# DLRM tower with a cross network on one core: `x_still` in three slots and lookups two chunks ahead

## The chip, the cores and the metric

The kernel runs on one core of a Trainium2 chip. Its time is the device time of one execution in microseconds (us), the median of several. The engines are TensorE (PE in the profile; PEld are its weight loads), VectorE (DVE), ScalarE (ACT), GpSimd (POOL) and SyncE (SP, its queue SPq), which issues nearly all DMAs.

## The reference

For 512 samples, 32 table rows of 16 numbers are looked up (one per field). On them runs a compressed interaction network of three layers, and on its sums and 16 dense features a small MLP:

```python
e = stack([tbl_f[ids[:, f]] for f in range(32)], axis=1)      # (512, 32, 16)
x0 = h = e
for i in range(3):
    z = (x0[:, :, None, :] * h[:, None, :, :]).reshape(B, F * G, E)
    y = relu(einsum('oc,bce->boe', W[i], z) + b[i])            # 128 outputs
    x_keep, h = (y[:, :64], y[:, 64:]) if i != 2 else (y, y)
    xs.append(x_keep)
z = sum(concatenate(xs, axis=1), axis=2)                       # (512, 256)
h = concatenate([z, dense_ctx], axis=1)
h = relu(h @ W_top1 + b_top1); h = relu(h @ W_top2 + b_top2)
y = h @ W_top3
```

## The kernel before

**Chunks.** The 512 samples are 16 chunks of 32 samples, each 512 columns wide (sample by embedding lane). The 32 x 32 or 32 x 64 products of a column are made as 128-partition tiles: `x_rot` holds, for each of three slots (`SLOTS`), 16 tiles of the chunk's rows, each shifted by one row against the partitions; a tile is multiplied with `x_still` (layer 0) or with h (layers 1 and 2), and the product goes to TensorE with its weights. Layer 0 needs 5 tiles (two groups of two and a single one), layers 1 and 2 need 16 each, in 8 groups of 2. The profile's buffer `side` holds several PSUM tiles.

**A chunk's way in.** GpSimd looks up 8 times 128 rows into `emb` (`look_up`, L386, indirect DMAs); SyncE stores them three times over with six copies in a DRAM `scratch` (`store`, L300), and when all three DMAs have landed loads from it `x_still` in four DMAs (`load_still`, L306) and `x_rot` in two (`load`, L310): tiles 0 to 5 (1.5 MB, signalled on `s_x[k][0]`) and 6 to 15 (2.5 MB, `s_x[k][1]`). `x_still` has one buffer. ScalarE copies it to PSUM as `x_near` (`bring_near`, L595), VectorE multiplies three tiles with it and writes the last product back over `x_still` (L460), where TensorE reads it (L680). So the load of the next `x_still` waits until TensorE has used that product: `sp.wait_ge(s_used[-1], ...)`.

**A step.** Step s holds layer 1 of chunk s, layer 0 of chunk s + 1 and layer 2 of chunk s - 1 (in the code: layers 0, -1 and 1). Each of their groups is of one of three kinds (`KINDS`): P, where TensorE multiplies in fp32 in four passes (L704); S and D, where the product and its weights are split into a high and a low part and TensorE makes six faster passes (L714 to L716). For S the product is made by VectorE in SBUF (`rough`), rounded by ScalarE (`high_S`, L587) and subtracted by GpSimd (`low_S`, L396); for D the product is in PSUM and VectorE subtracts. TensorE takes groups in the order of `USE`.

**GpSimd's order.** At the start: chunks 0, 1 and 2, each a `number_rows` and 8 lookups. Then in step s: `number_rows(s + 3)`, four subtractions of layer 1, 8 lookups of chunk s + 3, three subtractions of layer 2.

**ScalarE's order in step 1.** Round groups 0, 2 and 3, `bring_near` of chunk 2, hand on h of chunk 0 to layer 2 (`hand_on(0, 1)`), keep two sums, round groups 4, 5 and 6, and so on. It issues no DMA.

**The first chunk.** SyncE stores chunk 0 in three DMAs, waits for them, then issues `x_rot` tiles 0 and 1 (512 KB), the four `x_still`, tiles 2 to 4 (768 KB), 5 to 7 (768 KB) and 8 to 15 (2 MB), without a wait between. TensorE runs unused matmuls (`keep_warm`) before and after layer 0 of chunk 0.

Of the kernel before, what the change touches and what calls it, by code (L numbers as in the profile page):

```python
# [32 lines left out]
ALU = mybir.AluOpType  # L33
# [3 lines left out]
P = 128  # L37
# [112 lines left out]
def dlrm_tower(nc, ids, tables, dense, w0a, w0b, w_plain, w_split, cin_bias,  # L150
               top1, top1d, top2, bias2, top3, scratch, out):
    with ExitStack() as ctx:
# [10 lines left out]
        base_sb = ids_sb[:, B // Q:]  # L163
        rows_sb = sb("rows_sb", [P, SLOTS, JC], I32)
        emb = sb("emb", [P, SLOTS, JC, E])
        x_still = sb("x_still", [P, C])
        x_rot = sb("x_rot", [P, SLOTS, T, C])
        prod = sb("prod", [P, RING["P"], GT, C])
        rough = sb("rough", [P, RING["rough S"], GT, C])
# [42 lines left out]
        s_rows = sem("s_rows")  # L212
        s_gather = [sem(f"s_gather{k}") for k in range(SLOTS)]
        s_store = sem("s_store")
        s_start = [sem("s_start0"), sem("s_start1")]

        s_x = [[sem(f"s_x{a}{b}") for b in range(2)] for a in range(SLOTS)]
# [48 lines left out]

        def loads(i, k):

            return 16 * ((Q + 1) * (i + 1) - Q * (k == 0))

        def stored(c):

# [7 lines left out]
        def blocks(c, first, apart, times, parts):  # L280

            v = scratch[c, HALF * first:HALF * first + 1, :]
            return bass.AP(v.tensor, v.offset, [[C // Q, parts], [HALF * apart * C, times], [1, C // Q]])

        @block.sync
        def _(sp):
            sp.dma_start(ids_sb[:, :], ids).then_inc(s_ids, 16)
            sp.dma_start(w0_sb[:, :, :], w0a).then_inc(s_w0, 16)
            sp.dma_start(w0t_sb[:, :, :], w0b).then_inc(s_w0, 16)
            sp.dma_start(cb_sb[:, :], cin_bias).then_inc(s_cb, 16)  # L290
            sp.dma_start(w_stage, w_split).then_inc(s_stage, 16)
            sp.dma_start(wp_sb[:, :, :, :], w_plain).then_inc(s_wp, 16)

            def store(c, i, k):

                sp.wait_ge(s_gather[k], 16 * JC * (i + 1))
                rows = emb[:, k, :, :].rearrange("p (a j) e -> p a (j e)", a=1)
                for part, first, times in ((slice(0, P), 0, 3), (slice(0, G), 5, 2), (slice(G, P), 2, 1)):
                    n = part.stop - part.start
                    sp.dma_start(blocks(c, first, 3, times, n),  # L300
                                 rows[part, :, :].to_broadcast([n, times, JC * E])).then_inc(s_store, 16)

            def load_still(c, done):

                for q in range(Q):
                    sp.dma_start(x_still[F * q:F * q + F, :], scratch[c, STILL[q]:STILL[q] + F, :]).then_inc(done, 16)  # L306

            def load(c, k, t0, t1, done):

                sp.dma_start(x_rot[:, k, t0:t1, :].rearrange("p t n -> p (t n)"),  # L310
                             windows(c, t0, t1 - t0)).then_inc(done, 16)

            def fetch(c, k):

                sp.wait_ge(s_store, stored(c))

                sp.wait_ge(s_made[1], made(c - SLOTS, 1, PART // GT - 1))
                load(c, k, 0, PART, s_x[k][0])

                sp.wait_ge(s_used[-1], NG0 * c)  # L320
                load_still(c, s_x[k][0])
                sp.wait_ge(s_made[1], made(c - SLOTS, 1, NG - 1))
                load(c, k, PART, T, s_x[k][1])

            store(0, 0, 0)

            sp.wait_ge(s_store, stored(0))
            load(0, 0, 0, GT, s_start[0])
            load_still(0, s_start[0])  # L330
            load(0, 0, GT, T0 + 1, s_start[1])
            load(0, 0, T0 + 1, PART_0, s_x[0][0])
            load(0, 0, PART_0, T, s_x[0][1])

            store(1, 0, 1)

            sp.wait_ge(s_store, stored(1))
            load(1, 1, 0, PART, s_x[1][0])

            sp.wait_ge(s_used[-1], NG0)  # L340
            load_still(1, s_x[1][0])
            load(1, 1, PART, T, s_x[1][1])
            store(2, 0, 2)

            sp.wait_ge(s_store, stored(2))
            load(2, 2, 0, PART, s_x[2][0])

            sp.wait_ge(s_wlow, 1)
            load(2, 2, PART, T, s_x[2][1])

            sp.wait_ge(s_used[-1], NG0 * 2)
            load_still(2, s_x[2][0])
            store(3, 1, 0)
            with sp.Fori(1, (CHUNKS - 1) // SLOTS) as i:
                for k in range(SLOTS):

                    fetch(i * SLOTS + k, k)
                    store(i * SLOTS + k + 1, i + (k + 1) // SLOTS, (k + 1) % SLOTS)
            for c in range((CHUNKS - 1) // SLOTS * SLOTS, CHUNKS):
                fetch(c, c % SLOTS)  # L360
                if c + 1 < CHUNKS:
                    store(c + 1, (c + 1) // SLOTS, (c + 1) % SLOTS)

            sp.wait_ge(s_made[1], NG * (MLP_AFTER + 1))
            for dst, src in ((top1_sb, top1.rearrange("(k p) n -> p k n", p=P)), (top1d_sb, top1d),
                             (top2_sb, top2.rearrange("(k p) n -> p k n", p=P)),
                             (top3_sb[:, :], top3), (b2_sb[:, :], bias2), (dense_sb, dense)):
                sp.dma_start(dst, src).then_inc(s_top, 16)
            sp.wait_ge(s_ysb, len(LOTS))
            sp.dma_start(out, y_sb).then_inc(s_out, 16)  # L370
            sp.wait_ge(s_out, 16)

        @block.gpsimd
        def _(pool):
# [5 lines left out]
                nc.gpsimd.tensor_tensor(rows_sb[:, k, :], ids_sb[:, bass.ds(c * JC, JC)], base_sb,  # L380
                                        ALU.add).then_inc(s_rows, 1)

            def look_up(k):

                for j in range(JC):
                    nc.gpsimd.indirect_dma_start(  # L386
                        out=emb[:, k, j, :], out_offset=None, in_=tables,
                        in_offset=bass.IndirectOffsetOnAxis(ap=rows_sb[:, k, j:j + 1], axis=0),
                    ).then_inc(s_gather[k], 16)
# [8 lines left out]

            def step(s, i, k, edge):

                c, ahead = s + SLOTS, edge is None or edge + SLOTS < CHUNKS
                if ahead:
                    number_rows(c, k)
                if edge != LAST_STEP:
                    s_groups = [g for l, g in OF["S"] if l == 0]
                    for g in s_groups:
                        if ahead and g == s_groups[-1]:

                            pool.wait_ge(s_rows, c + 1)
                        take_low(s, k, 0, g)  # L410
                if ahead:
                    look_up(k)
                if edge != 0:
                    for g in [g for l, g in OF["S"] if l == 1]:
                        take_low(s - 1, k, 1, g)

            pool.wait_ge(s_ids, 16)
            for c in range(SLOTS):
                number_rows(c, c, False)

                pool.wait_ge(s_rows, c + 1)
                look_up(c)
            over_steps(pool, step)

        @block.vector
        def _(dve):
# [9 lines left out]
            def twice(v):  # L436
                return v.rearrange("p (a n) -> p a n", a=1).to_broadcast([P, GT, C])

            def layer0(c, k, edge):

                first = edge == -1
                near = x_still[:, :] if first else x_near[:, :]
                if not first:

                    dve.wait_ge(s_near, c)
                for g in range(NG0 - 1):
                    if first:

                        dve.wait_ge(s_start[g], 16 * (1 if g else Q + 1))
                    last = last_user("P", c - 1, k - 1, edge, -1, g)  # L450
                    if last:

                        dve.wait_ge(s_used[last[1]], used(*last))
                    nc.vector.tensor_tensor(prod[:, slot("P", k - 1, -1, g), :, :], x_rot[:, k, GT * g:GT * g + GT, :],  # L454
                                            twice(near), ALU.mult).then_inc(s_made0, 1)
# [1 line left out]

                    dve.wait_ge(s_made0, NG0 - 1)

                nc.vector.tensor_tensor(x_still[:, :], x_rot[:, k, T0, :], near, ALU.mult).then_inc(s_made0, 1)  # L460

            def make(s, k, edge, layer, g):

# [35 lines left out]
            def step(s, i, k, edge):  # L499
# [15 lines left out]
                        if g == SUM2_AFTER and edge not in (0, 1):  # L515
                            sum_lanes(s - 2, 1)
                if edge is None or s + 1 < CHUNKS:
                    layer0(s + 1, (k + 1) % SLOTS, edge)
                if edge == 0:
                    return  # L520

# [14 lines left out]

            SUM2_AFTER, SUM1_AFTER = 6, 2
            assert KINDS[0][-1] != "D" and KINDS[1][-1] != "D"
            layer0(0, 0, -1)
            over_steps(dve, step)  # L540

            dve.wait_ge(s_m2, 2 * (N2 // P))
# [5 lines left out]
        def _(act):  # L548

            act.wait_ge(s_stage, 16)  # L550
            nc.scalar.activation(w_high[:, :, :, :].rearrange("p k t o -> p (k t o)"), w_stage,
                                 ACT.Copy).then_inc(s_whigh, 1)
            act.wait_ge(s_cb, 16)

            def relu(dst, c, layer, part):
# [33 lines left out]

            def bring_near(c, i, k):  # L590

                act.wait_ge(s_x[k][0], loads(i, k))

                act.wait_ge(s_made0, NG0 * c)
                nc.scalar.activation(x_near[:, :], x_still[:, :], ACT.Copy).then_inc(s_near, 1)  # L595

            def hidden1(n):

# [68 lines left out]
        def _(pe):  # L667
            def layer0(c, k, first):
# [3 lines left out]
                for g in range(NG0 - 1):  # L672

                    pe.wait_ge(s_made0, NG0 * c + g + 1)
                    for t in range(GT):
# [1 line left out]
                                              start=g == 0 and t == 0, stop=False)  # L677
                    mm.then_inc(s_used[-1], 1)
                pe.wait_ge(s_made0, NG0 * (c + 1))
                nc.tensor.matmul(y[0][:, :], w0_sb[:, T0, :], x_still[:, :],  # L680
                                 start=False, stop=True).then_inc(s_used[-1], 1)

            def layer(s, k, l, edge, between=None, at_group=None):
# [195 lines left out]
```

## Time and profile before

| | |
|---|---|
| time, median of 3 runs | 527.06 us (525.26 to 529.51) |
| profiled execution | 528.16 us, span 526.2 us |
| mean granted clock of TensorE | 0.986 of full speed |
| busy: PE, PEld, DVE, ACT, POOL | 490.0 (93%), 307.1, 437.4 (83%), 273.5 (52%), 394.4 us (75%) |
| DMA | 81.23 MB, mean 154 GB/s |
| tiles 5 to 7 and 8 to 15 of chunk 0, issue to landing | 6.2 us (median of two such sizes) and 11.6 us |

The span is the time between the first and last instruction that the profiler saw. Busy times add up what an engine executed; a wait is charged to the engine's idle time and to what ended it. A busy share says little about a stretch, so the rows below cut the span into pieces.

### The profile page before, as it was taken

To read this page: it belongs to the slowest core of one execution; us is meant where nothing else is said; L and a number is where in the kernel's file an instruction comes from. 1 tells how busy PE (TensorE), PEld (TensorE's weight loads), DVE (VectorE), ACT (ScalarE), POOL (GpSimd) and SP (SyncE) were. 2 spreads that over 40 slices of the span, in tenths; PEclk is the share of its full clock that TensorE was granted. 3 is DMA by queue.
4 is the path that set the end of the run, shared out by engine and by line. 5 is a ranking of instruction groups with operands and counts; after the bars stand their busy time and mean duration, and the time that the engine had idled before them with its cause. 6 is when DMAs were issued, how large, how long until landed. Compare 5 with 4: busy or idle time off the path is not lost.

```text
span 526.2 us, 5469 instructions
## 1 busy us (share of the span) xinstructions
PE 490.0 (93%) x1642; PEld 307.1 (58%) x1642; DVE 437.4 (83%) x405; ACT 273.5 (52%) x313; POOL 394.4 (75%) x260
## 2 busy tenths in 40 slices
PE   0568859999999999999999999999999999999997
PEld 0225535656565666667575657565666666574656
DVE  0374668999999999999999999999999999984650
ACT  2042346566565647474747565565647474734331
POOL 6889668788888889798889888888888474752440
PEclk9998969999999999999999999999999999999999
DMA  6668805546463717182735445463727080200000
GB/s 219 212 245 321 338 10 168 198 146 222 140 227 93 275 48 297 24 288 78 260 105 192 174 164 201 144 222 123 245 78 287 18 322 2 84 3 0 1 0 0
DMA packets 24054, 81.23 MB, mean 154 GB/s; under 512 B 4931, under 2 KB 16835, under 8 KB 19942
## 3 DMA queue, kind: packets, MB, share of 16 engines
q1 hardware_dynamic: 19942, 79.98, 42.0%
q0 software_dynamic: 4096, 1.06, 1.9%
q8 instruction: 8, 0.13, 0.1%
q14 instruction: 8, 0.07, 0.0%
HBM read 76.30 MB, written 4.72 MB: 154 GB/s over the span
## 4 chain that ended last, share of the span: by engine, by line
PE 87%; POOL 6%; DMA 3%; issue 2%; ACT 1%; DVE 0%; SPq 0%; DVEq 0%
PE y L704 16%; PE side L676 10%; PE side L704 10%; PE side L714 8%; PE side L716 8%; PE side L715 8%; PE y L714 7%; PE y L716 7%; PE y L715 7%; POOL emb L386 5%; PE side L680 2%; DMA x_still<-scratch 2%; PE side L777 2%; POOL low_S L396 1%; PE side L744 1%
## 5 line engine op out<-in xcount | busy, mean ns | idle before, releaser
L396 POOL TENSOR_TENSOR low_S<-rough,high_S 128x1024 fp32r<-128x1024 f32 x112 | 265.7, 2397 | 75.2 <-ACT high_S L587 75.0
L386 POOL DMA_INDIRECT emb<-in_tables,rows_sb x128 | 125.8, 983 | 36.8 <-issue 34.6
L587 ACT ACTIVATE high_S<-rough 128x1024 fp32r<-128x1024 f32 x112 | 118.5, 1058 | 52.7 <-DVE rough L474 51.6
L482 DVE TENSOR_TENSOR low_D<-rough_d,high_D 128x1024 fp32r<-128x1024 f32 x64 | 78.3, 1224 | 30.3 <-ACT high_D L587 29.8
L704 PE MATMUL y<-prod,wp_sb 128*128 128x512 f32 x200 | 94.1, 593 | 0.5 <-DVE prod L474 0.5
L474 DVE TENSOR_TENSOR rough<-x_rot,side 128x1024 f32<-128x1024 f32 x64 | 77.6, 1213 | 8.0 <-ACT side L556 8.0
L587 ACT ACTIVATE high_D<-rough_d 128x1024 fp32r<-128x1024 f32 x64 | 65.7, 1027 | 33.9 <-PE side L716 18.9
L714 PE MATMUL side<-high_S,w_high 128*128 128x512 f32 x120 | 59.5, 496 | 8.2 <-POOL low_S L396 8.2
L556 ACT ACTIVATE kept<-side,cb_sb 64x512 f32<-64x512 f32 x31 | 21.2, 683 | 86.8 <-PE side L716 86.4
L474 DVE TENSOR_TENSOR prod<-x_rot,h 128x1024 f32<-128x1024 f32 x48 | 58.4, 1216 | 1.8 <-PE side L704 1.8
L676 PE MATMUL side<-prod,w_sb 128*128 128x512 f32 x128 | 58.0, 594 | 1.6 <-DVE prod L454 1.6
L704 PEld LDWEIGHTS y<-prod,wp_sb 128*128 128x128 f32 x200 | 37.6, 189 | 36.1 <-issue 33.5
L474 DVE TENSOR_TENSOR rough<-x_rot,h 128x1024 f32<-128x1024 f32 x48 | 58.3, 1216 | 0.1
L704 PE MATMUL side<-prod,wp_sb 128*128 128x512 f32 x120 | 57.8, 604 | 0.0
L714 PE MATMUL y<-high_S,w_high 128*128 128x512 f32 x104 | 48.4, 465 | 4.8 <-POOL low_S L396 4.8
L716 PE MATMUL side<-high_S,w_low 128*128 128x512 f32 x120 | 47.5, 396 | 0.0
L715 PE MATMUL side<-low_S,w_high 128*128 128x512 f32 x120 | 47.3, 394 | 0.0
L716 PE MATMUL y<-high_S,w_low 128*128 128x512 f32 x104 | 41.3, 397 | 0.0
L715 PE MATMUL y<-low_S,w_high 128*128 128x512 f32 x104 | 41.0, 394 | 0.0
L676 PEld LDWEIGHTS side<-prod,w_sb 128*128 128x128 f32 x128 | 24.0, 189 | 27.3 <-issue 23.8
L714 PE MATMUL y<-high_D,w_high 128*128 128x512 f32 x68 | 39.8, 585 | 0.0
L474 DVE TENSOR_TENSOR rough_d<-x_rot,h 128x1024 f32<-128x1024 f32 x32 | 39.2, 1224 | 0.0
(66 smaller groups left out, 651.5 us busy)
## 6 DMA issues: line engine op xcount, KB each, us to landing
x_rot<-scratch SPq DMA_DIRECT2D x15, 2560.0 KB, 9.1
x_rot<-scratch SPq DMA_DIRECT2D x15, 1536.0 KB, 6.2
x_still<-scratch SPq DMA_DIRECT2D x64, 64.0 KB, 3.5
scratch<-emb SPq DMA_DIRECT2D x16, 192.0 KB, 8.7
emb<-in_tables,rows_sb POOLq DMA_INDIRECT x128, 2.5
x_rot<-scratch SPq DMA_DIRECT2D x1, 2048.0 KB, 11.6
x_rot<-scratch SPq DMA_DIRECT2D x2, 768.0 KB, 6.2
x_rot<-in_w_split SPq DMA_DIRECT2D x1, 1408.0 KB, 8.7
```

What stands on the lines that cost most here:

```text
L386: nc.gpsimd.indirect_dma_start(out=emb[:, k, j, :], out_offset=None, in_=tables, in_offset=bass.IndirectOffsetOnAxis(ap=rows_sb[:, k, j:j ...
L396: nc.gpsimd.tensor_tensor(low["S"][:, at, :, :], rough[:, slot("rough S", k, layer, g), :, :], high["S"][:, at, :, :].bitcast(F32), ALU.su ...
L474: nc.vector.tensor_tensor(dst, x_rot[:, (k - layer) % SLOTS, GT * g:GT * g + GT, :], twice(h[layer][:, :]), ALU.mult).then_inc(s_made[laye ...
L482: nc.vector.tensor_tensor(low["D"][:, at, :, :], rough_d[:, :, :], high["D"][:, at, :, :].bitcast(F32), ALU.subtract).then_inc(s_low["D"][ ...
L556: return nc.scalar.activation(dst, bank(c, layer)[part, :], ACT.Relu, bias=cb_sb[part, layer:layer + 1])
L587: nc.scalar.activation(high[kind][:, slot(f"parts {kind}", k, layer, g), :, :], src, ACT.Copy).then_inc(s_high[layer], 1)
L676: mm = nc.tensor.matmul(y[0][:, :], w0_sb[:, GT * g + t, :], prod[:, slot("P", k - 1, -1, g), t, :], start=g == 0 and t == 0, stop=False)
L680: nc.tensor.matmul(y[0][:, :], w0_sb[:, T0, :], x_still[:, :], start=False, stop=True).then_inc(s_used[-1], 1)
L704: mm = nc.tensor.matmul(total, wp_sb[:, OF["P"].index((l, g)), t, :], prod[:, slot("P", k, l, g), t, :], start=start and t == 0, stop=stop ...
L714: nc.tensor.matmul(total, w_hi, hi, start=start and t == 0, stop=False)
L715: nc.tensor.matmul(total, w_hi, lo, start=False, stop=False)
L716: mm = nc.tensor.matmul(total, w_lo, hi, start=False, stop=stop and t == GT - 1)
```

## The change

- `x_still` gets three slots (k, as `x_rot`), each with a semaphore `s_still[k]`. `fetch` issues a chunk's four `load_still` DMAs right after its stores have landed, ahead of the tiles, and no longer waits for the layer 0 of the chunk before. `bring_near` waits on `s_still[k]`, VectorE's layer 0 on `s_x[k][0]` as well.
- Chunk 0: the second and third store and three of the four `x_still` loads are issued by ScalarE, ahead of its wait for `cb_sb`, the others by SyncE. The loads of tiles 5 to 7 and 8 to 15 wait until tiles 0 and 1 and all of `x_still` have landed.
- Lookups: of chunk 2 only the first five lookups stand before step 0; the last three follow step 0's four subtractions. In step s (from 1 on) chunk s + 2 is looked up, instead of s + 3 in step s (from 0 on).
- The memory for the descriptors of GpSimd's DMAs is 4096 instead of 8192 bytes a partition (two more slots of `x_still` take 4096).

```diff
-        x_still = sb("x_still", [P, C])
+        x_still = sb("x_still", [P, SLOTS, C])
+        s_still = [sem(f"s_still{a}") for a in range(SLOTS)]
         def loads(i, k):
-            return 16 * ((Q + 1) * (i + 1) - Q * (k == 0))
+            return 16 * (i + 1)
+        def load_still(eng, c, k, quarters=range(Q)):
+            for q in quarters:
+                eng.dma_start(x_still[F * q:F * q + F, k, :],
+                              scratch[c, STILL[q]:STILL[q] + F, :]).then_inc(s_still[k], 16)
+        def store_piece(eng, c, k, at):
+            part, first, times = ((slice(0, P), 0, 3), (slice(0, G), 5, 2), (slice(G, P), 2, 1))[at]
+            n = part.stop - part.start
+            rows = emb[:, k, :, :].rearrange("p (a j) e -> p a (j e)", a=1)
+            eng.dma_start(blocks(c, first, 3, times, n),
+                          rows[part, :, :].to_broadcast([n, times, JC * E])).then_inc(s_store, 16)
             def fetch(c, k):
+                sp.wait_ge(s_used[-1], NG0 * (c - SLOTS + 1))
                 sp.wait_ge(s_store, stored(c))
+                load_still(sp, c, k)
                 sp.wait_ge(s_made[1], made(c - SLOTS, 1, PART // GT - 1))
                 load(c, k, 0, PART, s_x[k][0])
-                sp.wait_ge(s_used[-1], NG0 * c)
-                load_still(c, s_x[k][0])
                 sp.wait_ge(s_made[1], made(c - SLOTS, 1, NG - 1))
                 load(c, k, PART, T, s_x[k][1])
-            store(0, 0, 0)
+            sp.wait_ge(s_gather[0], 16 * JC)
+            store_piece(sp, 0, 0, 0)
             sp.wait_ge(s_store, stored(0))
             load(0, 0, 0, GT, s_start[0])
-            load_still(0, s_start[0])
+            load_still(sp, 0, 0, [Q - 1])
             load(0, 0, GT, T0 + 1, s_start[1])
+            sp.wait_ge(s_start[0], 16)
+            sp.wait_ge(s_still[0], 16 * Q)
             load(0, 0, T0 + 1, PART_0, s_x[0][0])
             load(0, 0, PART_0, T, s_x[0][1])
             store(1, 0, 1)
             sp.wait_ge(s_store, stored(1))
+            load_still(sp, 1, 1)
             load(1, 1, 0, PART, s_x[1][0])
-            sp.wait_ge(s_used[-1], NG0)
-            load_still(1, s_x[1][0])
             load(1, 1, PART, T, s_x[1][1])
             store(2, 0, 2)
             sp.wait_ge(s_store, stored(2))
+            load_still(sp, 2, 2)
             load(2, 2, 0, PART, s_x[2][0])
             sp.wait_ge(s_wlow, 1)
             load(2, 2, PART, T, s_x[2][1])
-            sp.wait_ge(s_used[-1], NG0 * 2)
-            load_still(2, s_x[2][0])
             store(3, 1, 0)
...
             def step(s, i, k, edge):
-                c, ahead = s + SLOTS, edge is None or edge + SLOTS < CHUNKS
+                c, k2 = s + 2, (k + 2) % SLOTS
+                ahead = edge is None or 0 < edge and edge + 2 < CHUNKS
                 if ahead:
-                    number_rows(c, k)
+                    number_rows(c, k2)
...
                 if ahead:
-                    look_up(k)
+                    look_up(k2)
+                if edge == 0:
+                    look_up(2, range(FIRST_2, JC))
+            FIRST_2 = 5
             for c in range(SLOTS):
                 number_rows(c, c, False)
                 pool.wait_ge(s_rows, c + 1)
-                look_up(c)
+                look_up(c, range(JC if c < 2 else FIRST_2))
...
+            act.wait_ge(s_gather[0], 16 * JC)
+            for at in range(1, STORES):
+                store_piece(act, 0, 0, at)
+            act.wait_ge(s_store, stored(0))
+            load_still(act, 0, 0, range(Q - 1))
...
             def bring_near(c, i, k):
-                act.wait_ge(s_x[k][0], loads(i, k))
+                act.wait_ge(s_still[k], 16 * Q * (i + 1))
...
-    nc = bacc.Bacc("TRN2", target_bir_lowering=False, num_devices=1, dynamic_dma_scratch_size=8192)
+    nc = bacc.Bacc("TRN2", target_bir_lowering=False, num_devices=1, dynamic_dma_scratch_size=4096)
```

## Rows read from the trace of the kernel before

**Rows 1.** Busy time of each engine by stretch: us, busy, clock, DMA share, GB/s

```profile
33.90:48.65 14.75, 9.07 (x29) 6.16 (x29) 10.32 (x10) 5.83 (x6) 13.66 (x10) 0.88 0.89 323
...
60.10:80.81 20.71, 13.21 (x40) 8.95 (x41) 13.09 (x13) 6.31 (x9) 11.70 (x8) 0.75 0.23 75
...
108.84:136.90 28.06, 28.06 (x97) 18.00 (x96) 26.90 (x26) 16.68 (x19) 24.33 (x16) 1.00 0.49 172
...
445.70:473.80 28.10, 28.10 (x98) 18.14 (x97) 25.70 (x24) 16.09 (x18) 16.65 (x7) 1.00 0.13 41
```

**Rows 2.** The same for TensorE alone: us, busy, granted clock, DMA share, GB/s

```profile
33.90:40.65 6.75, 1.95 (x4) 0.97 0.73 239
40.65:43.40 2.75, 2.75 (x7) 0.50 1.08 325
...
64.70:72.19 7.49, 0.01 (x1) 0.69 0.14 39
72.19:77.54 5.35, 5.35 (x11) 0.50 0.03 4
```

**Rows 3.** The chain that ended last, in time: start, us, what

```profile
54.65 11.39 DMA x_still<-scratch
...
66.06 0.60 ACT side L595
...
69.77 2.37 POOL low_S L396
```

**Rows 4.** Timeline of SyncE's queue: start, us, what it issued

```profile
35.96 0.33 SPq L310 DMA_DIRECT2D x_rot<-scratch  x1
...
50.81 0.82 SPq L310 DMA_DIRECT2D x_rot<-scratch  x2
53.21 1.95 SPq L306 DMA_DIRECT2D x_still<-scratch  x4
```

**Rows 5.** DMAs issued around 53, 85, 33, 37, 36 and 38.5 us; median us to landing

```profile
x_still<-scratch SPq DMA_DIRECT2D x4, 64.0 KB, 10.6
...
x_still<-scratch SPq DMA_DIRECT2D x4, 64.0 KB, 2.1
...
emb<-in_tables,rows_sb POOLq DMA_INDIRECT x3, 2.4
...
emb<-in_tables,rows_sb POOLq DMA_INDIRECT x1, 6.6
...
x_rot<-scratch SPq DMA_DIRECT2D x1, 1536.0 KB, 6.5
...
x_rot<-scratch SPq DMA_DIRECT2D x1, 2560.0 KB, 11.5
```

**Rows 6.** Timeline of GpSimd, lookups and subtractions

```profile
28.36 0.96 POOL L386 DMA_INDIRECT emb<-in_tables,rows_sb  x1 [0.27 <-POOL rows_sb L380]
...
38.24 9.39 POOL L396 TENSOR_TENSOR low_S<-rough,high_S 128x1024 fp32r<-128x1024 f32 x4
...
84.32 7.06 POOL L396 TENSOR_TENSOR low_S<-rough,high_S 128x1024 fp32r<-128x1024 f32 x3
```

**Rows 7.** DMAs issued from 109 to 119 us: count, KB, median us to landing

```profile
x_still<-scratch SPq DMA_DIRECT2D x4, 64.0 KB, 3.6
scratch<-emb SPq DMA_DIRECT2D x1, 192.0 KB, 8.8
emb<-in_tables,rows_sb POOLq DMA_INDIRECT x4, 5.3
```

**Rows 8.** Timelines of ScalarE and of VectorE around chunk 1's layer 0

```profile
59.29 1.02 ACT L587 ACTIVATE high_D<-rough_d 128x1024 fp32r<-128x1024 f32 x1
...
47.29 2.34 DVE L454 TENSOR_TENSOR prod<-x_rot,side 128x1024 f32<-128x1024 f32 x2
```

**Rows 9.** Timelines of TensorE and VectorE in a step

```profile
88.20 0.39 PE L714 MATMUL y<-high_S,w_high 128*128 128x512 f32 x1
...
104.12 2.34 DVE L454 TENSOR_TENSOR prod<-x_rot,side 128x1024 f32<-128x1024 f32 x2
```

More of the change, by code:

```diff
@@ L296, in store @@
                 sp.wait_ge(s_gather[k], 16 * JC * (i + 1))
[L297 to L306, printed above, removed]
+                for at in range(STORES):
+                    store_piece(sp, c, k, at)
             def load(c, k, t0, t1, done):
@@ L381, in number_rows, with look_up @@
                                         ALU.add).then_inc(s_rows, 1)
-            def look_up(k):
-                for j in range(JC):
+            def look_up(k, js=range(JC)):
+                for j in js:
                     nc.gpsimd.indirect_dma_start(
@@ L437, in twice, with layer0 @@
                 return v.rearrange("p (a n) -> p a n", a=1).to_broadcast([P, GT, C])
-            def layer0(c, k, edge):
+            def layer0(c, i, k, edge):
                 first = edge == -1
-                near = x_still[:, :] if first else x_near[:, :]
+                near = x_still[:, k, :] if first else x_near[:, :]
                 if not first:
                     dve.wait_ge(s_near, c)
+                    dve.wait_ge(s_x[k][0], loads(i, k))
                 for g in range(NG0 - 1):
                     if first:
-                        dve.wait_ge(s_start[g], 16 * (1 if g else Q + 1))
+                        dve.wait_ge(s_start[g], 16)
+                        dve.wait_ge(s_still[0], 16 * Q)
                     last = last_user("P", c - 1, k - 1, edge, -1, g)
@@ L458, in layer0 @@
                     dve.wait_ge(s_made0, NG0 - 1)
-                nc.vector.tensor_tensor(x_still[:, :], x_rot[:, k, T0, :], near, ALU.mult).then_inc(s_made0, 1)
+                nc.vector.tensor_tensor(x_still[:, k, :], x_rot[:, k, T0, :], near, ALU.mult).then_inc(s_made0, 1)
             def make(s, k, edge, layer, g):
@@ L517, in step @@
                 if edge is None or s + 1 < CHUNKS:
-                    layer0(s + 1, (k + 1) % SLOTS, edge)
+                    layer0(s + 1, i + (k + 1) // SLOTS, (k + 1) % SLOTS, edge)
                 if edge == 0:
@@ L538, in _ @@
             assert KINDS[0][-1] != "D" and KINDS[1][-1] != "D"
-            layer0(0, 0, -1)
+            layer0(0, 0, 0, -1)
             over_steps(dve, step)
@@ L590, in bring_near @@
             def bring_near(c, i, k):
-                act.wait_ge(s_x[k][0], loads(i, k))
+                act.wait_ge(s_still[k], 16 * Q * (i + 1))
                 act.wait_ge(s_made0, NG0 * c)
-                nc.scalar.activation(x_near[:, :], x_still[:, :], ACT.Copy).then_inc(s_near, 1)
+                nc.scalar.activation(x_near[:, :], x_still[:, k, :], ACT.Copy).then_inc(s_near, 1)
             def hidden1(n):
@@ L679, in layer0 @@
                 pe.wait_ge(s_made0, NG0 * (c + 1))
-                nc.tensor.matmul(y[0][:, :], w0_sb[:, T0, :], x_still[:, :],
+                nc.tensor.matmul(y[0][:, :], w0_sb[:, T0, :], x_still[:, k % SLOTS, :],
                                  start=False, stop=True).then_inc(s_used[-1], 1)
```

## Prediction

> **What bounds the kernel now.** I began with the busy shares in the table above, which call TensorE the busiest at 93%, then cut the span at the points where TensorE starts layer 0 of a chunk [rows 1]. The reader is to see one thing there: from 80.81 us on a step takes 28.06 to 28.10 us and TensorE is busy for all of it, at full clock. So whatever the change does in the steady steps is worth nothing unless it makes TensorE wait; time can be won only before 80.81. Of the stretches ahead of that, 33.90 to 48.65 has 14.75 - 9.07 = 5.7 us of idle TensorE and 60.10 to 80.81 has 20.71 - 13.21 = 7.5; the others between 18 and 60 us have 2.0 together. The last is one wait: 7.49 us idle, and behind it 5.35 us at half clock, the 1.2 GHz level [rows 2]. Half clock costs up to half of those 5.35 us, 2.7 us, so this one stall is worth about 10 us.
>
> The chain of work that ended last says what it is [rows 3]: SyncE issues the four `x_still` loads of chunk 2 at 53.21, the last lands after 11.39 us, and only then ScalarE copies `x_near` (66.06), hands on h of chunk 0, rounds group 4 (68.64), GpSimd subtracts it (69.77 to 72.14), and TensorE goes on at 72.19. Two causes stand in the SyncE rows [rows 4]: the one `x_still` buffer has to wait until layer 0 of chunk 1 is used, and by then 1.5 and 2.5 MB of `x_rot` for chunk 2 (50.81) are ahead of it. The DMA rows show what that costs: 10.6 us to landing behind those loads, 2.1 us where the engines are free [rows 5].
>
> **The change, part by part.**
>
> *Three slots, stills first.* Chunk 2's `x_still` no longer waits for layer 0 and no longer stands behind its tiles. It now waits only for the stores of chunk 2, which wait for its lookups. In place of the old stall the next late thing is therefore chunk 2's lookup chain, and the other part of the change makes this later.
>
> *Lookups.* Before, GpSimd starts chunk 2's eight lookups at 28.36 and ends them at 38.1, then does the four subtractions (9.39 us), then eight lookups of chunk 3 [rows 6]. A lookup is 0.94 us and 0.30 us of issue: (38.2 - 28.4) / 8, so they start 1.25 us apart. Now five come first: the last of them ends where the fifth ends now, 28.4 + 5 x 1.25 - 0.3 = 34.3. The subtractions run 34.35 to 43.75; their first input, rounded at 33.7 before, is ready. Three lookups follow at 43.9, 45.15 and 46.4 and end at 47.35, where chunk 2's lookups before ended at 38.1: 9.3 us later. Removed from this place are chunk 3's eight (10 us), which go behind step 1's subtractions, where chunk 4's stood.
>
> *Chunk 2's chain.* The last lookup, issued at 46.4, lands 2.4 us later with free DMA engines and 6.6 us later with a chunk load in flight [rows 5]. Chunk 1's 2.5 MB load is in flight until about 50 (38.51 + 11.5). I take 5 us, nearer the loaded row: 51.4. Three stores: the third starts 1.3 us after the first and lands 2.0 later (nothing else was in flight for chunk 3's stores, which took 1.9 to 2.3): 54.7. Four stills: the last starts 1.5 us in; it lands in 2.1 us with free engines and 3.6 with loads about [rows 5, 7]; I take 2.8: 59.1. The bounds are 48.8 + 3.2 + 3.6 = 55.6 and 53.0 + 3.6 + 5.1 = 61.7.
>
> *What ScalarE could do at best.* SyncE now issues chunk 1's four stills ahead of its six tiles, so those leave at about 38.1 instead of 35.96 and land 6.5 us later, at 44.6; VectorE's layer 0 of chunk 1 starts there and not at 47.29 [rows 4, 5, 8]. That is 2.7 us, and it hangs on new cover: without the earlier subtractions TensorE would still hold VectorE up to 47.29. ScalarE is then at `bring_near` of chunk 2 at 60.31 - 2.7 = 57.6 (it ended the rounding before it at 59.29 + 1.02 [rows 8]). So ScalarE waits 1.5 us for the still at 59.1, instead of 5.7 us, and all behind it moves from 66.06 to 59.1: **6.9 us**.
>
> *The clock.* TensorE's idle time before group 4 shrinks from 7.5 us to about 3.2: it arrives at 64.7 - 2.7 = 62.0 and group 4 is subtracted at 72.14 - 6.9 = 65.2. The other gap in the trace, 4.8 us before 40.65, was followed by 2.75 us at half clock [rows 2], a cost of 1.4 us against 2.7. A gap of 3.2 us has no row; its cost lies between 0 and 2.7. I take 1.4, so **1.3 us** come back.
>
> *GpSimd behind it.* It goes straight from the subtractions into eight lookups, which now hold chunk 3 but last the same (74.60 to 84.3 before), and the first subtraction of layer 2 ends 2.37 us after; TensorE takes it at 88.20, 1.5 us after it was ready at 86.7 [rows 6, 9]. So TensorE can win at most 6.9 + 1.5 = 8.4 by this path; 8.2 fits under it.
>
> *The start.* ScalarE issues two of the three stores and three of the four stills; it is idle there until 30.04, so its issuing is covered. SyncE needs 1.95 us for four stills [rows 4] and about as long for three stores; halved, and with the stills ahead of the rest, this brings chunk 0's last still from about 23.5 to about 22 and layer 0 of chunk 0 some 1.7 us forward. Held back are the 768 KB and 2 MB loads: issued at about 22.1 and 22.5 instead of 20.9 and 21.3, which with the 6.2 and 11.6 us to landing of the table above gives 28.3 and 34.1, where VectorE wants them at 29.7 and 34.3 (31.40 and 35.93 before, 1.7 earlier). No DMA time is lost, since the first five tiles still fill the engines. All of this is at nothing in my sum: the path that decides goes over GpSimd, whose first sixteen lookups don't move. If the held loads came 1 us later than reckoned, chunk 1 would be 1 us later, and that is covered by the 1.5 us that ScalarE waits. As to bandwidth from a second queue, the DMA share is already 0.89 in the stretch from 33.90 with one queue [rows 1]. The Trainium skill, "DMA: Bandwidth & Descriptors", section "Rules for kernel authors", says that spreading DMAs over engines saves only issue time. By that rule the second queue is worth the issue time, about 1 us, and no bandwidth; since the start is covered, the sum is the same either way.
>
> *Half the descriptor memory.* The trace of before shows no lookup held up by it: lookups kept their pace of 1.25 us while they took 6.6 us to land [rows 5], so five were in flight. Whether half as much holds five, no row shows. The cost lies between 0 and the rival below; I take 0. No run here shows that.
>
> *Steady steps.* Each keeps 8 lookups, 7 subtractions and the same DMAs. What is new is that a chunk's chain of lookup, store, still and tiles runs inside one step. Relative to TensorE's layer 0 (108.84): last lookup starts at +3.9 (112.74), lands by +9.2 at the present 5.3 [rows 7]; stores to +12.5; stills issued to +14.4; six tiles landed at +20.9. VectorE needs them at 104.12 + 28.07, that is +23.35 [rows 9]: 2.4 us to spare, and VectorE itself starts 4.7 us ahead of TensorE. Cost 0.
>
> **Sum.** 6.9 + 1.3 = 8.2 us. The profiled execution took 528.16 us (span 526.2, 2 us around it), so 520.0 for it; the median of the runs is 1.1 us lower, so **519.0**.
>
> **The rivals.**
> *Chunk 2 late.* The moved lookups land behind chunk 1's load and the chain ends at 61.7: 66.06 - 61.7 = 4.4 us and no clock back, 522.7. For it speaks the 6.6 us row. At the far end of this, with the stores also at their loaded 6.2 to 6.4 us, the still lands at about 66 and nothing is won: 527. Against: chunk 1's load has landed by then. Chances 0.13 and 0.05.
> *Better.* Still at or before 57.6, and no drop of the clock: 8.4 + 1.5 = 9.9 us, 517.2. Counted with the forecast.
> *Slower: the chain inside a step is too long.* Place: VectorE's layer 0 waits for the six tiles, in every steady step. With the loaded landings of today (lookup 5.3, stores 8.8 [rows 7], tiles 6.5 [rows 5]) it ends at +3.9 + 5.3 + 1.3 + 8.8 + 1.9 + 6.5 = +27.7: 4 us after VectorE wants it, of which TensorE has some 3.5 us of lead. It costs from the point at which the tiles land after about +26.8; at +28.4 it is 1.6 us in each of 12 steps, 19 us, 546. Against: the 8.8 us stood behind a 2.5 MB load, which now follows the stores. 0.06.
> *Slower: descriptor memory.* If only two lookups fit in flight, one takes 5.3 / 2 = 2.65 instead of 1.25 us, 11.2 us a chunk, and GpSimd, busy 24.3 of 28.1 us with some 2.4 us of issue on top, has 1.3 to spare: 9.9 us in each of some 13 steps, about 130 us. Against: the pace kept with five in flight. 0.02.
>
> **How the numbers follow.** Forecast, with its better end (517.2 to 521.8): 0.72. The rest, 0.02, is other slower causes. About 1%, 5.3 us, is what a measurement of this kernel can tell from no change. Gains over 5.3 are the forecast and a few hundredths of the late case: 0.75; within 1%: 0.16; slower: 0.09. The range takes the worked bounds, 517.2 and 522.7, and the spread of the runs (525.26 to 529.51): 515.5 to 524.
>
> **What would show it.** Right: no row of ScalarE waiting over 3 us for `x_still`; chunk 2's stills landing near 59; `x_near` of chunk 2 at about 59; TensorE's idle time before its group 4 about 3 us; layer 0 of chunk 2 on TensorE at about 72.6 instead of 80.81; steps of 28.07 us from there. Wrong: lookups more than 1.3 us apart; TensorE waiting for `prod` of layer 0 in steady steps; or chunk 2's still after 62.

## The result and the profile after

The changed kernel takes 519.63 us (median of four runs, 517.44 to 520.00) beside 526.86 us for the kernel before: ratio 0.9851, 95% interval 0.9813 to 0.9889. The forecast was 519.0. The profiled execution went from 528.16 to 520.00 us and its span from 526.2 to 518.1, 8.1 us against the 8.2 of the sum.

The chain that ended last in the changed kernel, start and us, in place of [rows 3]:

```profile
37.41 6.47 DMA x_rot<-scratch
...
43.96 1.23 DVE prod L468
45.19 0.14 issue
45.32 5.37 PE side L695 x8
...
58.72 0.60 ACT side L614
...
62.44 2.38 POOL low_S L404
...
72.64 3.43 PE side L695 x8
```

The 11.39 us for `x_still` are gone. ScalarE makes `x_near` of chunk 2 (the line `ACT side L614`) at 58.72 instead of 66.06, GpSimd subtracts group 4 at 62.44 instead of 69.77, and TensorE starts layer 0 of chunk 2 at 72.64 instead of 80.97: 8.3 us earlier, and the rest of the span keeps the distance. But the chain doesn't come over chunk 2's lookups, as I had it. It comes over chunk 1: its six tiles, issued behind its stills, land at 43.9, and then its layer 0 takes 5.37 us. TensorE alone, by stretch (us, busy, granted clock, DMA share, GB/s), beside [rows 2]:

```profile
45.32:50.69 5.37, 5.37 (x9) 0.68 0.66 275
50.69:63.06 12.37, 11.78 (x41) 1.00 0.69 255
63.06:64.86 1.80, 0.00 (x2) 1.00 1.15 489
64.86:69.91 5.05, 5.05 (x11) 0.66 0.36 148
...
100.68:128.75 28.07, 28.07 (x97) 1.00 0.46 173
```

Two stretches ran in part at the 1.2 GHz level: chunk 1's layer 0, which at full clock takes 3.67 us in the trace of before, and the one behind group 4's wait. The idle time ahead of group 4 is 1.80 us instead of 7.49. A steady step is 28.07 us, as in [rows 1].

SyncE's queue in the changed kernel (start, us, what it issued) shows chunk 2's chain, beside [rows 4]:

```profile
35.63 1.73 SPq L289 DMA_DIRECT2D x_still<-scratch  x4
37.41 0.90 SPq L317 DMA_DIRECT2D x_rot<-scratch  x2
50.65 1.71 SPq L297 DMA_DIRECT2D scratch<-emb  x3
53.70 1.72 SPq L289 DMA_DIRECT2D x_still<-scratch  x4
```

The steady steps' DMAs issued from 100 to 400 us (count, KB, median us to landing), beside [rows 7] (there from 109 to 119 us):

```profile
x_rot<-scratch SPq DMA_DIRECT2D x11, 2560.0 KB, 11.6
x_rot<-scratch SPq DMA_DIRECT2D x11, 1536.0 KB, 6.0
x_still<-scratch SPq DMA_DIRECT2D x44, 64.0 KB, 1.8
scratch<-emb SPq DMA_DIRECT2D x11, 192.0 KB, 2.0
emb<-in_tables,rows_sb POOLq DMA_INDIRECT x85, 2.3
```

Stores land after 2.0 instead of 8.8 us and stills after 1.8 instead of 3.6; the 2.5 MB load that was issued ahead of the stores now follows them. That is real and worth nothing: TensorE was busy for all of a step before, and is now.

### The profile page after: what moved, and what is told of

Same layout as the page of the kernel before. It is cut to its first block, busy times and chain, and to the rows that moved or that the text cites. A ratio compares the mean times of both kernels' runs of the same rounds, so it can differ in the third digit from the quotient of the medians.

```text
span 518.1 us, 5472 instructions
## 1 busy us (share of the span) xinstructions
PE 489.3 (94%) x1642; PEld 305.6 (59%) x1642; DVE 437.3 (84%) x405; ACT 273.5 (53%) x313; POOL 394.3 (76%) x260
## 3 DMA queue, kind: packets, MB, share of 16 engines
q0 software_dynamic: 4096, 1.06, 1.9%
## 4 chain that ended last, share of the span: by engine, by line
PE 88%; POOL 4%; DMA 3%; issue 1%; DVE 1%; ACT 1%; SPq 1%; DVEq 0%; ACTq 0%
PE y L723 16%; PE side L695 10%; PE side L723 10%; PE side L733 8%; PE side L735 8%; PE side L734 8%; PE y L733 7%; PE y L735 7%; PE y L734 7%; POOL emb L394 4%; PE side L699 2%; PE side L796 2%; DMA x_rot<-scratch 1%; DMA emb<-in_tables,rows_sb 1%; PE side L763 1%
## 5 line engine op out<-in xcount | busy, mean ns | idle before, releaser
L606 ACT ACTIVATE high_S<-rough 128x1024 fp32r<-128x1024 f32 x112 | 118.5, 1058 | 52.5 <-DVE rough L488 51.4
L695 PE MATMUL side<-prod,w_sb 128*128 128x512 f32 x128 | 59.4, 608 | 4.6 <-DVE prod L468 4.6
L488 DVE TENSOR_TENSOR rough_d<-x_rot,side 128x1024 f32<-128x1024 f32 x32 | 39.1, 1223 | 0.0
```

What stands on the lines that cost most here:

```text
L488: nc.vector.tensor_tensor(dst, x_rot[:, (k - layer) % SLOTS, GT * g:GT * g + GT, :], twice(h[layer][:, :]), ALU.mult).then_inc(s_made[laye ...
L606: nc.scalar.activation(high[kind][:, slot(f"parts {kind}", k, layer, g), :, :], src, ACT.Copy).then_inc(s_high[layer], 1)
L695: mm = nc.tensor.matmul(y[0][:, :], w0_sb[:, GT * g + t, :], prod[:, slot("P", k - 1, -1, g), t, :], start=g == 0 and t == 0, stop=False)
```

## The experiments

To compare starts I read one mark in each profile, the time at which TensorE begins layer 0 of chunk 3; behind it all kernels run the same 28.07 us steps. It is 108.84 before and 100.52 in the changed kernel. The first line of each, in the order `before`, changed, `slots_only`, `lookups_only`, `no_start`, `start_only` (the runs are described below):

```profile
108.84 3.59 PE L676 MATMUL side<-prod,w_sb 128*128 128x512 f32 x8
100.52 3.59 PE L695 MATMUL side<-prod,w_sb 128*128 128x512 f32 x8
101.74 3.59 PE L685 MATMUL side<-prod,w_sb 128*128 128x512 f32 x8
108.26 3.59 PE L680 MATMUL side<-prod,w_sb 128*128 128x512 f32 x8
98.19 3.59 PE L687 MATMUL side<-prod,w_sb 128*128 128x512 f32 x8
107.76 3.59 PE L696 MATMUL side<-prod,w_sb 128*128 128x512 f32 x8
```

A mark comes from one execution of each kernel, and it has a scatter of its own. VectorE starts chunk 0 at 24.09 in the changed kernel and at 22.83 in `warm`, whose start is the same code. Differences of about 1 us between marks are not read as an effect.

**The slots alone, the lookups alone.** `slots_only` is the changed kernel with the old order of lookups and the old start. The main lines (`...` stands for what is left out, among it SyncE's old store and loads of chunk 0):

```diff
-                c, k2 = s + 2, (k + 2) % SLOTS
-                ahead = edge is None or 0 < edge and edge + 2 < CHUNKS
+                c, k2 = s + SLOTS, k
+                ahead = edge is None or edge + SLOTS < CHUNKS
...
-                look_up(c, range(JC if c < 2 else FIRST_2))
+                look_up(c)
...
-            sp.wait_ge(s_start[0], 16)
-            sp.wait_ge(s_still[0], 16 * Q)
...
-                store_piece(act, 0, 0, at)
...
-            load_still(act, 0, 0, range(Q - 1))
```

> The three slots with the stills issued ahead of the tiles, and half the descriptor memory; lookups and start as before the change. My theory (the stall of step 1 goes because x_still of chunk 2 no longer stands behind 4 MB of tiles): the still lands near 54, ScalarE reaches bring_near at 60.3 without a wait, so 66.06 becomes 60.3 and some 6 us are won, plus up to 1 of clock: 520 to 521.5. Rival (the reordered lookups are what brings it): within 2 us of before, 525 to 527.

Measured: 522.18 us, 0.9906 (0.9876 to 0.9937), a little above the range of the expectation. ScalarE makes `x_near` of chunk 2 at 60.19, without a wait for it; the mark is 101.74. So the slots alone take away the stall, 7.1 us by the mark. GpSimd gives some of it back: TensorE waits 1.1 us for the first subtraction of layer 2, which follows eight lookups.

`lookups_only` is the kernel before with GpSimd's new order and nothing else.

> Only GpSimd's order changes: five of chunk 2's lookups ahead of step 0, three behind its subtractions, and lookups two chunks ahead; x_still keeps its one buffer and is loaded behind the tiles. My theory: chunk 2's still is issued near 56 behind 4 MB of tiles and lands at about 66, as before, so nothing is won: 526 to 528. Rival (the lookups bring it): 521 or less.

Measured: 529.32 us, 1.0055 (1.0030 to 1.0079): slower than before, and above the 526 to 528 expected. ScalarE's timeline and TensorE's wait:

```profile
66.52 0.60 ACT L599 ACTIVATE side<-x_still 128x512 f32<-128x512 f32 x1 [10.65 <-DMA x_still<-scratch]
```

```profile
PE side L718 <- POOL low_S L396: 12.4, 1, 12.4
```

Chunk 1 is through earlier, so TensorE and ScalarE merely wait longer for the same still: 12.4 instead of 7.5 us. The rival that the lookups by themselves bring the gain falls. Its profiled execution (527.84 us, mark 108.26) was its fastest; where the others lost 1.0 to 2.7 us more, no profile shows.

**The start.** `no_start` is the changed kernel with SyncE issuing everything for chunk 0 and nothing held back; `start_only` the kernel before with the start of the change alone.

> The whole change without its start: SyncE issues all stores and stills of chunk 0, no load is held back. My theory: the start is worth nothing, because layer 0 of chunk 0 ends at the same 29.8 us in both traces: 519.6, within 1 us of the changed kernel. Rival (two queues and the hold clear the way for chunk 1's lookups and stores): 521 or more.

> Only the start of the change: two stores and three stills of chunk 0 issued by ScalarE, tiles 5 to 15 held back; all else as before. My theory: nothing, 526.5 within 1.5 us, with chunk 0's last still landing near 24 as in the changed kernel, not near 22. Rival: a start 1.7 us earlier carries to the end, 525.

Measured: `no_start` 520.40 us, 0.9872 (0.9842 to 0.9902), the mark at 98.19; `start_only` 527.19 us, 1.0015 (1.0000 to 1.0029), the mark at 107.76.

`no_start` is also `slots_only` with the new order of lookups, and that pair shows what the order is worth once the slots are there: chunk 1's layer 0 starts on TensorE at 44.93 instead of 48.49, `x_near` of chunk 2 is made at 56.63 instead of 60.19, and the mark is 98.19 instead of 101.74. VectorE starts chunk 0 at 22.46 and 22.48 in the two, so this is no scatter of the start. It is 3.5 us at the mark, from a part that alone brought 0.6; chunk 1 can use its earlier subtractions only if chunk 2's still is there in time. In the time the step is 522.18 to 520.40 us, and the intervals overlap.

The start on top of the old kernel stands 1.1 us earlier at the mark, about the mark's own scatter, and brings nothing in the time; `start_only`'s VectorE begins chunk 0 at 22.98, so its still landed a good 1 us earlier than the expectation's 24. In the changed kernel the start does not show in the time either (the intervals overlap), and the mark even stands 2.3 us earlier without it. For there the clock did not fall: TensorE's timeline of `no_start` has chunk 1's layer 0 in 3.67 us, after 1.48 us of idle time, against 5.37 us after 2.57 us in the changed kernel:

```profile
44.93 3.67 PE L687 MATMUL side<-prod,w_sb 128*128 128x512 f32 x8 [1.48 <-DVE prod L465]
```

```profile
45.32 5.37 PE L695 MATMUL side<-prod,w_sb 128*128 128x512 f32 x8 [2.57 <-DVE prod L468]
```

`still_first` asks why chunk 0's still landed at 24.05 in the changed kernel, although its loads go out earlier on two queues. There ScalarE's last two stills take 4.6 us (median) from issue to landing, beside 768 KB of tiles on SyncE's queue. The edit:

```diff
-            load(0, 0, 0, GT, s_start[0])
             load_still(sp, 0, 0, [Q - 1])
+            load(0, 0, 0, GT, s_start[0])
+            sp.wait_ge(s_still[0], 16 * Q)
             load(0, 0, GT, T0 + 1, s_start[1])
```

> The changed kernel with chunk 0's four stills ahead of all tiles, and tiles 2 to 4 held until they have landed. My theory (in the changed kernel the last still of ScalarE's queue lands late because 768 KB of tiles go out beside it on SyncE's queue): the last still lands near 21, VectorE starts near 21.8 instead of 24.1. The time stays at 519.6 within 1 us, since the start does not decide. Rival (a second queue's DMAs land late by themselves): still near 24.

Measured: 519.71 us, 0.9866 (0.9834 to 0.9899). VectorE's timeline, `still_first` first, then the changed kernel:

```profile
21.83 1.23 DVE L469 TENSOR_TENSOR prod<-x_rot,x_still 128x1024 f32<-128x1024 f32 x1 [4.91 <-DMA x_still<-scratch]
25.71 1.28 DVE L469 TENSOR_TENSOR prod<-x_rot,x_still 128x1024 f32<-128x1024 f32 x1 [2.66 <-DMA x_rot<-scratch]
```

```profile
24.09 2.36 DVE L468 TENSOR_TENSOR prod<-x_rot,x_still 128x1024 f32<-128x1024 f32 x2 [7.31 <-DMA x_still<-scratch]
```

VectorE starts 2.3 us earlier than in the changed kernel, and 1.0 us earlier than in `warm`, whose start is the changed kernel's. The slowest of the four stills lands after 3.6 us instead of 5.5, although three of them are on ScalarE's queue as before. So the tiles beside them made them late, and not the second queue by itself; how much of the 2.3 us is this and how much is scatter, these runs do not part. The held tiles then come later (25.71).

The time stays, but the mark does not: it is 97.47, 3.1 us ahead of the changed kernel's, because chunk 1's layer 0 took 3.67 us behind 1.49 us of idle time and the clock held behind group 4's wait too. The profiled execution lost that again behind the last layer 2: 13.1 us to the end of the span, where the changed kernel has 9.9 (the tail, below).

**The clock in the gaps.** `warm` is the changed kernel with unused matmuls in the two idle gaps (`...` marks what is left out; the numbers stand for the kernel's constants `WARM_0`, `WARM_1` and `WARM_AT`):

```diff
-                    layer(0, 0, 0, 0, lambda: layer0(1, 1, False), L0_WITHIN)
+                    layer(0, 0, 0, 0, lambda: (keep_warm(3, y[1]), layer0(1, 1, False)), L0_WITHIN)
...
+                    if edge == 1 and l == 0 and n == 4:
+                        pe.wait_ge(s_kept[1], 1)
+                        keep_warm(2, y[2][:, :])
```

> The changed kernel with unused matmuls in TensorE's two idle gaps: six passes of 0.43 us ahead of chunk 1's layer 0 (idle 2.57 us in the changed kernel) and four ahead of step 1's group 4 (idle 1.80 us). My theory (the half clock behind the first gap lies on the deciding path): chunk 1's layer 0 takes 3.67 instead of 5.37 us, x_near of chunk 2 comes 1.4 to 1.7 us earlier, the second stretch at half clock goes too, and then GpSimd's lookups cap the gain, with TensorE waiting 0.5 to 1.5 us for the first subtraction of layer 2: 517 to 518, layer 0 of chunk 3 at 98.2 instead of 100.5. Rival (the clock falls whatever TensorE does in the gaps): 519.6, unchanged.

Measured: 518.87 us (517.30 to 522.09), 0.9878 (0.9835 to 0.9920); the mark at 97.94, the profiled execution 517.30 us at a mean clock of 0.999. Both half-clock stretches are gone. Chunk 1's layer 0 ends 3.0 us earlier than in the changed kernel: 1.7 us are the clock, 1.3 us its earlier start, 44.06 instead of 45.32, which this edit didn't bring. `x_near` of chunk 2 comes at 56.40, where ScalarE waits 0.67 us for the still: here chunk 2's lookup chain decides, as I had forecast it, but at 56.4 and not at 59.1. And the cap shows, as [rows 6, 9] had it: TensorE waits 1.1 us in step 1 for the first subtraction behind the lookups,

```profile
PE y L737 <- POOL low_S L404: 1.1, 1, 1.1
```

so that 2.6 us remain at the mark. So the half clock lay on the deciding path, with 1.7 us at chunk 1's layer 0. The median lies above the 517 to 518 expected and 0.8 us under the changed kernel's, less than its interval can tell; one of the four executions took 522.09 us.

**Eight lookups first, and the tail.** `first8` is the changed kernel with `FIRST_2 = JC`.

> The changed kernel with all eight lookups of chunk 2 ahead of step 0's subtractions. My theory: subtractions 3.7 us later, so chunk 1's layer 0 starts near 47.5 instead of 45.3; chunk 2's still is early, but ScalarE reaches it near 60: 521 to 522, with 2 us given back. Rival (the splitting at five doesn't matter because ScalarE waits for nothing): 519.6.

Measured: 523.41 us, 0.9924 (0.9894 to 0.9954), above the 521 to 522 expected, yet the mark is 100.59, as in the changed kernel, and the profiled execution took 519.85 us. Its first subtraction is late and chunk 1's layer 0 starts at 47.05 instead of 45.32, but it runs at full clock; ScalarE takes its result at the same 51.6 us. What the four earlier subtractions win, 1.7 us, is what the clock took. Its seven executions fall into two groups, 519.85 to 520.69 and 523.41 to 523.94. The profiles show where such a difference can come from. TensorE in the last stretches of `no_start`, and then of the changed kernel (us, busy, clock, DMA share, GB/s):

```profile
509.50:513.50 4.00, 3.53 (x13) 0.50 0.00 0
513.50:519.50 6.00, 3.72 (x19) 0.50 0.00 0
```

```profile
508.10:512.10 4.00, 4.00 (x22) 1.00 0.00 0
512.10:518.10 6.00, 3.23 (x29) 0.88 0.00 0
```

`slots_only` and `still_first` have it too. From the end of the last layer 2 to the end of the span it is 13.6 us in `no_start` (505.9 to 519.5), 13.1 in `slots_only` and `still_first`, and 9.9 in the changed kernel (508.2 to 518.1). The small 64-column matmuls of the last MLP part come eight in a row, and from the last of them on the clock falls or does not. `no_start_tail` puts the pair of unused passes that stood behind them between the fourth and the fifth; `first8_tail2` has such pairs behind the fourth and the eighth. The edit of `first8_tail2` (`no_start_tail` has `if n == 1`):

```diff
                     nc.tensor.matmul(total, top1d_sb[:, cols], dense_sb[:, rows], start=False, stop=False)
-                keep_warm(WARM_LAST, rough_d[:, 0, :])
+                    if n % 2:
+                        keep_warm(WARM_LAST, rough_d[:, 0, :])
```

> The change without its start, and with the one unused matmul pair of the last MLP part moved between the small matmuls. In the profile of the kernel without the start the last 10 us ran at half clock and took 3.7 us more than in the changed kernel. My theory: eight small matmuls in a row let the clock fall there, and the pair between them holds it: the last 10 us at full clock, 517.5 to 518.5. Rival (the tail's clock falls in some executions whatever is done): 520.4, with executions 3 us apart.

> The kernel with eight lookups first, whose executions fell into two groups (519.9 to 520.7 and 523.4 to 523.9 us), with a pair of unused matmul passes behind the second and behind the fourth of the small matmul groups of the last MLP part, instead of one pair at the end; this adds 0.86 us of TensorE work. My theory (the two groups are the tail with and without half clock): all executions between 520.5 and 521.8, none over 522.5. Rival (the groups come from the start of the kernel): two groups stay, 521 and 524.5.

Measured: `no_start_tail` 518.41 us (517.95 to 519.07), 0.9847 (0.9819 to 0.9875). That is within the expectation, but its profile has the clock at half for the last 6 us all the same: the pair moved the fall about 2 us later and did not stop it, so the mechanism of the expectation is not shown. `first8_tail2` 521.12 us (520.88 to 521.72), 0.9898 (0.9864 to 0.9933): one group of four, all within the range given, with the clock in the profile full until some 2 us before the end, as in the changed kernel. This speaks for the tail as what parts the two groups of `first8`, whose 3.5 us are the size of the tail's 3.7. It doesn't prove it: no execution of the slower group has a profile, and four executions can miss a group by chance.

**Both together.** `best` is `no_start` with one unused matmul (two passes) ahead of chunk 1's layer 0, two ahead of group 4, and the two pairs in the tail.

> The three slots and the reordered lookups without the change of the start, unused passes in both early gaps (two ahead of chunk 1's layer 0, four ahead of group 4) and in the tail at two places. My theory: layer 0 of chunk 3 at about 98, as in the kernel without the start change, capped by GpSimd's subtraction behind the lookups; the tail at full clock plus 0.86 us: 517 to 518, every execution within 1 us. Rival (the tail's clock falls all the same in some executions): 517.5 to 521, median near 520.

Measured: 518.42 us (five of six executions 517.74 to 518.53, one 521.42), 0.9853 (0.9822 to 0.9884); the mark at 97.67, mean clock 1.000. The median is above the 517 to 518 expected. It is not to be told from the changed kernel (0.9851) by its ratio, and the execution at 521.42 is what the rival said.

## Why the prediction was right, and where not

- **What bounds it.** Right. Steps of 28.07 us, TensorE without a wait, all gain ahead of 80.81.
- **Stills no longer behind the tiles.** Right, and the gain hangs on it: the slots alone bring 7.1 us at the mark, the lookups alone 0.6 and a slower time. On top of the slots the lookups bring 3.5 more, which I had only as 2.7 us of an earlier chunk 1.
- **Chunk 2's chain.** The order was right, each size a little large: lookup landed 50.6 (51.4), last still issued near 55 and landed near 57 (59.1). The last lookup took 4.6 us (I took 5), the stills 1.9 (2.8).
- **ScalarE at best at 57.6.** This term was mis-sized: it was ready at 58.7. VectorE's layer 0 of chunk 1 began at 43.96, 0.6 us ahead of my 44.6, but on TensorE it took 5.37 instead of 3.67 us, and 57.6 - 0.6 + 1.7 = 58.7. This error and that of the lookup chain stand against each other, 58.72 against 59.1, and 7.3 us came out instead of 6.9. That the number is so near is in part luck. The reason I gave for the 6.9, that ScalarE waits for the still, is wrong in the changed kernel; it is right in `warm`, where the wait is 0.67 us.
- **The clock.** The step that failed. I priced only the gap ahead of group 4: 1.3 us back, with 3.2 us of idle time left. Measured were 8.78 - 7.78 = 1.0 (72.19 to 80.97 before, 64.86 to 72.64 after), with 1.80 us left. And I did not ask what the idle time ahead of chunk 1's layer 0 does to the clock: 2.57 us, of which 0.98 is VectorE's wait for the six tiles that now follow the stills, and the rest mostly VectorE's first product. It cost 1.7 us on the deciding path in the profiled execution. Not in every one: the execution of 517.44 us had a mean clock of 0.999.
- **GpSimd behind it.** Right as a cap, and wherever the clock holds it is what ends the gain: 1.1 us of waiting in `warm`, `no_start`, `still_first` and `best`.
- **The start at nothing.** Right in the result, wrong in its picture: chunk 0's last still landed at 24.05 and not at 22, and layer 0 of chunk 0 ended at the same 29.8 us. Over all profiles VectorE starts chunk 0 between 22.4 and 23.9 with the old start and between 22.8 and 24.1 with the change's start, so no gain stands out. The Trainium skill, "DMA: Bandwidth & Descriptors", section "Rules for kernel authors" (a second issuing engine saves only issue time), fits this: issuing the stores took 1.4 instead of 1.8 us and the loads landed no earlier.
- **Descriptor memory.** No cost: lookups stay 1.25 us apart in the changed kernel also while one takes 6.05 us to land (26.43 to 32.48). Four more were issued in that time, so as far as this shows five in flight fit in 4096 bytes.
- **The chain inside one step.** The rival did not come. By the table above a lookup lands 3.0, the stores 6.8 and six tiles 0.5 us faster than in its bound, and TensorE waits for nothing.

What stays open: why the tail's clock falls in some executions and kernels and not in others. The traces show that it does and what it costs; they don't show what decides it. Open too is why four executions of `lookups_only` were 1.0 to 2.7 us slower than its profiled one.

## What to carry to other kernels

When a wait behind a queue of large loads goes, ask what is late next and price both: here ScalarE's own readiness, chunk 2's lookups and GpSimd's order lay within about 2 us of each other, so taking one away wins little before the next one holds. For the same reason a part can be worth nothing alone and 3.5 us on top of another, so parts are tried both ways. An idle gap that a change opens costs no more than its length if the clock holds behind it, and more if it falls; look for the full-clock length of the same instructions elsewhere in the trace. And where the time scatters by more than its parts are worth, compare kernels at a mark inside the span before reading medians, and look at what the mark itself scatters by.

## What the runs showed of the hardware that I had not expected

- Half clock followed an idle gap of 2.57 us but none of 1.48, 1.49 or 0.85 us ahead of chunk 1's layer 0; ahead of group 4 a gap of 1.80 us was followed by it in the changed kernel, and gaps of 1.80 us in `slots_only` and 1.86 us in `no_start` were not. The Trainium skill, "TensorE: Matmul & The Clock Gate", section "Part 1: The HAM clock gate", says that the same kernel shows different lengths at low clock from run to run; the runs of the changed kernel, with mean clocks of 0.991 to 0.999 and spans of 515.6 and 517.6 to 518.1 us, agree.
- Matmuls of 64 columns in a row, with hardly any idle time between, were followed by half clock in the profiles of `no_start`, `slots_only`, `still_first` and, behind the next eight, `no_start_tail`, and not in the others: up to 3.7 us more in the last 10 us of a 520 us kernel.
- A 64 KB load on ScalarE's queue took up to 5.5 us to land when 768 KB went out beside it on SyncE's queue (the slowest of four in the changed kernel; 4.7 in `start_only`, 5.7 in `first8`); with the tiles held the slowest took 3.6.
